# The last stage of criss-cross attention: seven block products for two row groups in place of eight

### What does this kernel compute?

```
q = x @ Wq + bq;  k = x @ Wk + bk;  v = x @ Wv + bv      # x: (8, 96, 96, 512); q, k: 64 channels; v: 512
sv = einsum('bhwc,bgwc->bhwg', q, k), -1e30 where h == g  # along the column
sh = einsum('bhwc,bhuc->bhwu', q, k)                      # along the row
a  = softmax(concatenate([sv, sh], -1));  av, ah = a[..., :H], a[..., H:]
y  = einsum('bhwg,bgwc->bhwc', av, v) + einsum('bhwu,bhuc->bhwc', ah, v)
out = y * gamma + x                                       # all float32
```

### What does the change do?

Two groups (rows of 4) form a pair; call them left and right. The 512 channels in and the 512 channels out are each cut in two halves, so that a pair is a product of 2x2 blocks, eight block products in the code before. The new code makes seven block products from sums and differences of blocks, and accumulates them in two PSUM chains (ALPHA and BETA, two banks each) which VectorE reads seven times a pair (`read_sum`). Four of the seven weight blocks are sums made by GpSimd in stage B. Of four operand sums a pair, VectorE makes t1 and t2, GpSimd t4 and t3; all are 128x768. `mixed` is laid out by group, channel block, row and column, and the row part is added in place. The splits are made per product and half, ScalarE adds the bias to x ahead of the read, x and the output are moved in halves of a group, and there is one `pt_rows` in place of two, its transposes landing in a bank of the row mixing.

```diff
-    mixed = Place(nc, SBUF_BASE, kq_at).tensor("mixed", [P, KC, W, H])
+    mixed = Place(nc, SBUF_BASE, kq_at).tensor("mixed", [P, GR, KC, R, W])
...
+    A12, A11, S1, S2, S3, S4, A22 = range(7)
     c = Place(nc, kq_at, free_at)
...
+    PRODUCTS = ((A12, BETA, True), (A11, ALPHA, True), (S1, BETA, True), (S2, ALPHA, False), (S3, ALPHA, False),
+                (S4, BETA, False), (A22, ALPHA, False))
+    N = len(PRODUCTS)
...
+    def operand(p, q):
+        if q == 2:
+            return whole(t1)
+        half, side = ((1, 0), (0, 0), None, (0, 0), (0, 1), (1, 1), (1, 0))[q]
+        return part(p, half, side)
+    def operand_lo(p, q):
+        if q < 2:
+            return whole(op_lo[q])
+        if q == 2:
+            return whole(t1_lo)
+        half, side = (None, None, None, (0, 0), (0, 1), (1, 1), (1, 0))[q]
+        return part_lo(p, half, side)
...
+    def turned_bank(g):
+        return B_PT if g == 1 else C_Z[0]
+    W_STEPS = {FIRST_W_V: (A12, A11), FIRST_W_V + 1: (S1, A22), FIRST_W_V + 2: (S2, S3), FIRST_W_V + 3: (S4,)}
+    W_ORDER = [q for i in sorted(W_STEPS) for q in W_STEPS[i]]
+    W_COUNT = len(W_ORDER)
...
+        def sum_weights():
...
+            nc.gpsimd.tensor_tensor(w_sum[S1][:, :, :], w_part(0, 1), w_part(1, 1), ALU.add).then_inc(w_sum_made, 1)
+            pool.wait_ge(w_sum_made, 1)
+            nc.gpsimd.tensor_tensor(w_sum[S2][:, :, :], w_sum[S1][:, :, :], w_part(0, 0), ALU.subtract).then_inc(w_sum_made, 1)
+            nc.gpsimd.tensor_tensor(w_sum[S3][:, :, :], w_part(0, 0), w_part(0, 1), ALU.subtract).then_inc(w_sum_made, 1)
+            pool.wait_ge(w_sum_made, 2)
+            nc.gpsimd.tensor_tensor(w_sum[S4][:, :, :], w_part(1, 0), w_sum[S2][:, :, :], ALU.subtract).then_inc(w_sum_made, 1)
...
+        def sum_operands(p):
+            pool.wait_ge(t2_made, p + 1)
+            pool.wait_ge(op_lo_made, N * p + 2)
+            nc.gpsimd.tensor_tensor(operand(p, 6), part(p, 1, 0), operand(p, 3), ALU.subtract).then_inc(t4_made, 1)
+            nc.gpsimd.tensor_tensor(operand(p, 4), part(p, 1, 1), part(p, 0, 1), ALU.subtract).then_inc(t3_made, 1)
+        normalise_rows(0)
+        normalise_rows(1)
+        for p in range(PAIRS):
+            if p < PAIRS - 1:
+                normalise_rows(2 * p + 2)
+                normalise_rows(2 * p + 3)
+            sum_operands(p)
...
-        def project_v(g):
...
+        def product(p, q):
...
+            weight, chain, first = PRODUCTS[q]
+            n = p * N + q
+            pe.wait_ge(op_hi_made, n + 1)
+            if n == 0:
+                pe.wait_ge(wv_lo_made, W_COUNT)
+                pe.wait_ge(col_kept[2], GC)
+            if n == 1:
+                pe.wait_ge(col_kept[0], GC)
+                pe.wait_ge(col_kept[1], GC)
+            reads = {0: 3 * p, 2: 3 * p + 1, 5: 3 * p + 2} if chain == BETA else {1: 4 * p, 3: 4 * p + 1, 4: 4 * p + 2, 6: 4 * p + 3}
+            if reads[q]:
+                pe.wait_ge(beta_read if chain == BETA else alpha_read, reads[q])
+            hi = op_hi[n % HI]
+            lo = operand_lo(p, q)
+            for m in range(KH):
                 cols = slice(m * P, (m + 1) * P)
-                for k in range(KC):
-                if m == 0:
-                for k in range(KC):
+                y = banks[chain][:, m, 0:TOK]
+                for k in range(KH):
+                    nc.tensor.matmul(y, w_hi[weight][:, k, cols], hi[:, k, :], start=first and k == 0, stop=False, skip_group_check=True)
+                    nc.tensor.matmul(y, w_lo[weight][:, k, cols], hi[:, k, :], start=False, stop=False, skip_group_check=True)
+            pe.wait_ge(op_lo_made, n + 1)
+            for m in range(KH):
+                cols = slice(m * P, (m + 1) * P)
+                y = banks[chain][:, m, 0:TOK]
+                for k in range(KH):
+                    last = nc.tensor.matmul(y, w_hi[weight][:, k, cols], lo[:, k * TOK:(k + 1) * TOK], start=False, stop=k == KH - 1,
+                                            skip_group_check=True)
+                last.then_inc(product_made, 1)
...
-        pipeline(GR, [(1, within(mix_rows, 1, GR)), (2, within(turn_p_rows, 2, GR)), (0, project_v)])
+            nc.tensor.matmul(bank[B_Z[0]], w_hi[A12][:, 0, 0:P], whole(w_hi[A12]), start=True, stop=True)
+        mix_rows(1)
+        for p in range(PAIRS):
+            more = p < PAIRS - 1
+            product(p, 0)
+            if more:
+                turn_p_rows(2 * p + 2)
+            product(p, 1)
+            if more:
+                mix_rows(2 * p + 2)
+            product(p, 2)
+            if more:
+                turn_p_rows(2 * p + 3)
+            product(p, 3)
+            if more:
+                mix_rows(2 * p + 3)
+            product(p, 4)
+            product(p, 5)
+            product(p, 6)
...
-        def split_mix_high(g):
...
+        def split_high_half(p, q):
+            n = p * N + q
+            if q in (0, 1):
+                act.wait_ge(row_added, 4 * p + 2)
+            elif q == 5:
+                act.wait_ge(row_added, 4 * p + 4)
+            else:
+                act.wait_ge({2: t1_made, 3: t2_made, 4: t3_made, 6: t4_made}[q], p + 1)
+            if n >= HI:
+                act.wait_ge(product_made, 2 * (n - HI + 1))
+            nc.scalar.copy(whole(op_hi[n % HI]), operand(p, q)).then_inc(op_hi_made, 1)
+        def add_bias(b, p):
+            if b == 0 and p == 0:
+                act.wait_ge(bias_out_made, 1)
+            act.wait_ge(xo_loaded[b], (p + 1) * 16)
+            for m in range(KH):
+                nc.scalar.activation(xo[b][:, m, :], xo[b][:, m, :], ACT.Identity, bias=bias_of(b, m)).then_inc(xo_biased[b], 1)
...
+        def add_part(g, h, at):
+            for r in (2 * h, 2 * h + 1):
+                dve.wait_ge(row_mixed[r], g + 1)
+            rows = mixed[:, g, :, 2 * h:2 * h + 2, at].rearrange("c k r w -> c r k w")
+            return nc.vector.tensor_tensor(rows, banks[2 + h][:, :, 0:KC * W].rearrange("c r (k w) -> c r k w", k=KC)[:, :, :, at],
+                                           rows, ALU.add)
...
-        def split_mix_low(g):
...
+                dve.wait_ge(wv_lo_made, W_COUNT)
+            for h in range(R // 2):
+                add_part(g, h, slice(W - S if g == 0 else 0, W)).then_inc(row_added, 1)
+        def split_low_half(p, q):
+            n = p * N + q
+            dve.wait_ge(op_hi_made, n + 1)
+            if 2 <= q <= 5:
+                dve.wait_ge({2: t2_made, 3: t4_made, 4: t3_made, 5: t3_made}[q], p + 1)
+            nc.vector.tensor_tensor(operand_lo(p, q), operand(p, q), whole(op_hi[n % HI]).bitcast(FP32), ALU.subtract).then_inc(op_lo_made, 1)
+        def read_sum(p, q):
+            chain = PRODUCTS[q][1]
+            b = (LEFT_1, LEFT_1, RIGHT_2, RIGHT_1, RIGHT_2, RIGHT_1, LEFT_2)[q]
+            dve.wait_ge(xo_biased[b], KH * (p + 1))
+            if q == 1:
+                dve.wait_ge(beta_read, 3 * p + 1)
+            if q == 4:
+                dve.wait_ge(beta_read, 3 * p + 2)
+            if q == 5:
+                dve.wait_ge(alpha_read, 4 * p + 2)
+            if p == PAIRS - 1 and q == N - 1:
+                for m in range(KH):
+                    dve.wait_ge(product_made, 2 * (p * N + q) + m + 1)
+                    nc.vector.tensor_tensor(xo[b][:, m, :], banks[chain][:, m, 0:TOK], xo[b][:, m, :], ALU.add).then_inc(alpha_read, 1)
+            else:
+                dve.wait_ge(product_made, 2 * (p * N + q + 1))
+                nc.vector.tensor_tensor(xo[b][:, :, :], banks[chain][:, :, 0:TOK], xo[b][:, :, :], ALU.add).then_inc(
+                    beta_read if chain == BETA else alpha_read, 1)
+        def make_t1(p):
+            dve.wait_ge(row_added, 4 * (p + 1))
+            if p >= 1:
+                dve.wait_ge(product_made, 2 * (N * (p - 1) + 3))
+            nc.vector.tensor_tensor(operand(p, 2), part(p, 0, 1), part(p, 0, 0), ALU.subtract).then_inc(t1_made, 1)
+        def make_t2(p):
+            dve.wait_ge(t1_made, p + 1)
+            dve.wait_ge(op_lo_made, N * p + 2)
+            nc.vector.tensor_tensor(operand(p, 3), part(p, 1, 1), operand(p, 2), ALU.subtract).then_inc(t2_made, 1)
+        add_rows(0)
+        split_low_half(0, 0)
+        split_low_half(0, 1)
+        add_rows(1)
+        make_t1(0)
+        make_t2(0)
+        for p in range(PAIRS):
+            more = p < PAIRS - 1
+            read_sum(p, 0)
+            read_sum(p, 1)
+            split_low_half(p, 2)
+            if p:
+                split_low_half(p, 3)
+            if more:
+                add_rows(2 * p + 2)
+            if not p:
+                split_low_half(p, 3)
+            read_sum(p, 2)
+            split_low_half(p, 4)
+            read_sum(p, 3)
+            split_low_half(p, 5)
+            split_low_half(p, 6)
+            if more:
+                add_rows(2 * p + 3)
+            read_sum(p, 4)
+            if more:
+                split_low_half(p + 1, 0)
+                make_t1(p + 1)
```

(122 more changed lines are left out.)

145 lines of the change are left out of this document (67 added, 78 removed).

### What did one profiled run look like?

One profiled execution on the slowest core, in us unless ns is written; L12 is line 12 of the kernel. 1 busy time (PEld: TensorE's weight loads), 2 busy tenths in 40 slices (PEclk: granted clock), 3 DMA queues, 4 the chain that ended last, 5 costly groups with the idle time before them and its releaser, 6 DMA issues.

```text
span 482.8 us, 16008 instructions; the slowest of 8 cores (475.7 to 482.8 us)
## 1 busy us (share of the span) xinstructions
PE 467.2 (97%) x5906; PEld 433.6 (90%) x5906; DVE 323.0 (67%) x529; ACT 194.6 (40%) x605; POOL 102.0 (21%) x133
## 2 busy tenths in 40 slices
PE   8999999889999989699999999999999999999997
PEld 4799998578898978699999999999999999999997
DVE  3899998878787763465666666666555666666662
ACT  4599997778787884211111111111111111111110
POOL 6444444944444101000000001100010100000000
PEclk9999999999999998799999999999999999999999
DMA  7999995848888899667788778876787878788433
GB/s 208 322 304 319 293 300 182 194 126 211 205 210 208 190 222 215 170 170 220 219 220 221 208 209 217 229 211 206 212 220 211 238 208 220 209 222 225 162 132 132
DMA packets 33627, 103.81 MB, mean 215 GB/s; under 512 B 5648, under 2 KB 11792, under 8 KB 33552
## 3 DMA queue, kind: packets, MB, share of 16 engines
q1 hardware_dynamic: 33552, 102.78, 77.1%
HBM read 80.35 MB, written 22.41 MB: 213 GB/s over the span
## 4 chain that ended last, share of the span: by engine, by line
PE 89%; DMA 3%; issue 2%; DVE 2%; POOL 1%; SPq 1%; ACT 0%; DVEq 0%; ACTq 0%; POOLq 0%
PE bank L589 14%; PE bank L668 14%; PE bank L669 14%; PE bank L673 14%; PE bank L576 13%; PE bank L468 4%; PE bank L492 3%; PE bank L485 3%; PE bank L488 3%; PE bank L503 3%; PE bank L521 2%; DMA xa<-xt 2%; DMA xc<-x 1%; POOL k_cols L448 1%; POOL q_cols L447 1%
## 5 line engine op out<-in xcount | busy, mean ns | idle before, releaser
L668 PE MATMUL bank<-mix_hi,w_v_hi 128*128 128x384 f32 x384 | 131.5, 342 | 0.0
L669 PE MATMUL bank<-mix_hi,w_v_lo 128*128 128x384 f32 x384 | 129.1, 336 | 0.0
L943 DVE TENSOR_TENSOR mix_sum<-bank,mixed 128x384 f32<-128x384 f32 (+2 forms) x100 | 76.0, 821 | 50.7 <-PE bank L589 50.5
L576 PE MATMUL bank<-pt_cols,xc 128*64 128x96 f32 x1536 | 75.7, 254 | 7.4 <-issue 5.5
L673 PE MATMUL bank<-mix_lo,w_v_hi 128*128 128x384 f32 x384 | 82.3, 335 | 0.0
L576 PEld LDWEIGHTS bank<-pt_cols,xc 128*64 128x64 f32 x1536 | 68.1, 141 | 13.2 <-issue 9.2
L986 DVE SCALAR_TENSOR_TENSOR xo<-bank,bias_out,xo 128x384 f32<-128x384 f32 x96 | 56.9, 612 | 30.7 <-PE bank L673 30.7
L458 POOL TENSOR_TENSOR e_in<-e_in,factor_t 96x384 f32<-96x384 f32 x24 | 21.7, 904 | 261.8 <-DMA e_in<-row_exps 235.5
L762 ACT COPY pt_rows<-bank 128x288 f32<-128x288 f32 x24 | 9.6, 401 | 158.5 <-PE bank L468 158.5
L668 PEld LDWEIGHTS bank<-mix_hi,w_v_hi 128*128 128x128 f32 x384 | 72.1, 188 | 0.1
L669 PEld LDWEIGHTS bank<-mix_hi,w_v_lo 128*128 128x128 f32 x384 | 72.2, 188 | 0.0
(11 more groups left out here) (67 smaller groups left out, 524.9 us busy)
## 6 DMA issues: line engine op xcount, KB each, us to landing
xc<-x SPq DMA_DIRECT2D x96, 192.0 KB, 4.3
xr<-x SPq DMA_DIRECT2D x96, 192.0 KB, 5.2
xo<-xt SPq DMA_DIRECT2D x24, 768.0 KB, 7.2
out<-xo SPq DMA_DIRECT2D x23, 768.0 KB, 4.3
xa<-xt SPq DMA_DIRECT2D x22, 768.0 KB, 10.7
row_exps<-e_rows SPq DMA_DIRECT2D x24, 144.0 KB, 4.0
e_in<-row_exps SPq DMA_DIRECT2D x24, 144.0 KB, 4.7
xa<-xt SPq DMA_DIRECT2D x8, 192.0 KB, 5.6
```

The lines of the kernel that those rows point to most:

```text
L576: last = nc.tensor.matmul(bank[B_Z[s]][at:at + MIX_COLS, k * H:(k + 1) * H], xc[n % XC][:, k * P + at:k * P + at + MIX_COLS], pt_cols[i % ...
L668: nc.tensor.matmul(y, w_v[0][:, k, cols], mix_hi[g % 2][:, k, :], start=k == 0, stop=False)
L669: nc.tensor.matmul(y, w_v[1][:, k, cols], mix_hi[g % 2][:, k, :], start=False, stop=False)
L943: return nc.vector.tensor_tensor(mix_sum[g % 2][:, :, cols], bank[C_Z[r]][:, 0:KC * W].rearrange("c (k w) -> c k w", k=KC)[:, :, at], mixe ...
```

### What were the times without the change?

| | |
|---|---|
| time, median of 3 runs | 484.95 us (484.2 to 485.66) |
| the profiled execution: its own time | 484.32 us |
| its span on the slowest core, core 5 | 482.8 us (all cores: 475.7 to 482.8) |
| busy: TensorE, VectorE, ScalarE, GpSimd | 467.2, 323.0, 194.6, 102.0 us |
| share of TensorE in the chain of waits that ended last | 89% |
| mean granted TensorE clock, core 5 | 0.988 |
| DMA | 103.81 MB, mean 215 GB/s |

### Faster or slower?

The edit hardly moved the run time (-0.39%).

| | before | after |
|---|---|---|
| time, median of 20 runs each | 484.75 us | 482.31 us (479.03 to 485.99) |
| ratio, 95% interval | | 0.9961 [0.9944, 0.9978] |
| cores of the profiled execution | 475.7 to 482.8 us | 469.1 to 481.2 us |
| busy on the slowest core: TensorE, VectorE, ScalarE, GpSimd | 467.2, 323.0, 194.6, 102.0 us | 449.6, 387.9, 290.9, 152.8 us |

A forecast was written before the change was run, and what follows sets the result against it. The prediction took TensorE to bound stage C before, with VectorE coming level after the change. 485 us less 18 us in stage C plus 2 us given back made 469, rounded to 468 us, range 460 to 480.

The forecast's parts named there:

- the period near 22 us: Stage C: each pair was to take near 22 us, 1.5 us less over 12 pairs, 18 us gained.
- the 0.6 us of stalls a pair: Stage C: TensorE's waits for reads and sums, lifting a pair from 21.4 us of its own work to near 22 us.
- the 17 us forecast: Whole kernel: the net gain forecast, from 485 us to 468 us.
- TensorE bounds stage C before: Stage C, old kernel: TensorE busy for all 11.80 us of a group's period, VectorE for 7.28 us.
- 12 of 96 matmuls fewer: Stage C projection: each pair loses 12 of 96 matmuls, 2.1 us, so TensorE's period falls from about 23.5 to 21.4 us.
- the ceiling: Stage C: the most that fewer projection matmuls could save, 25 us over 12 pairs.
- The saving counted for 12 pairs: Stage C: the gain of 1.5 us a pair was taken for all 12 pairs, 18 us.
- The add in line: Stage C, VectorE: 768 columns in 1.0 us, where the strided add took 0.85 us for 384; about 20 us a pair.
- Stage B and the start give back 1 to 3 us: Strided copies into `mixed`, seven split weights for four, and a later first product at the first pair cost 1 to 3 us.
- The way to the slower side: Stage C: add at 1.7 us, GpSimd's sums slowing VectorE to 24 us a pair; about 494 us; slower had chance 0.09.

### Why was the prediction wrong?

The main cause: of the 20 us that TensorE could have been spared in stage C (the part with the row mixing and the projection), most came back as stalls, because two things that follow TensorE ran out of slack at once. VectorE works 18.2 us of a pair (two groups of four rows) that takes 21.75 us where nothing is late, in a strict order. And the four half-group buffers of x go through VectorE's read of the PSUM chain into them, store, load and bias in turn, with every store's completion awaited on SyncE's one queue. Where a load came late, ScalarE made the next high part late, VectorE stood behind it, and TensorE waited for VectorE's next read. Taking away the buffers' waits alone gave 473.7 us, shortening VectorE's reads alone 474.8 us, both 468.0 us, where the changed kernel takes 479 to 482 us and the kernel before 482.4 to 484.8 us.

The step that failed is the period near 22 us for every pair and every core, and in it the 0.6 us of stalls a pair. That term was sized by VectorE's amount of work alone and put the store, wait, load and bias behind each read at nothing. With these waits taken away the time, 473.7 us, is inside the range of 460 to 480 us. Even so it is only 8.7 us below its kernel before, half of the 17 us forecast.

Point by point:

- TensorE bounds stage C before: right. It was busy for all of 272.6 us on the slowest core, and had the same 272.5 to 273.4 us on every core.
- 12 of 96 matmuls fewer, and 21.4 us a pair as TensorE's own pace, from 23.5 us: the pace was right, the saving somewhat high. With both limits lifted a pair took 21.47 us. Before, it was 23.3 us and not 23.5, so a pair could give 1.8 us and not 2.1. The largest saving seen in stage C was 272.6 - 252.5 = 20 us, where the ceiling was put at 25.
- The saving counted for 12 pairs: wrong for the last. It has no row mixing behind which VectorE can work, and TensorE sat idle for 2.2 us in it (0.3, 0.7 and 1.2 us) on every core, with the buffers' waits and without. That is as much as its 12 matmuls save.
- The add in line takes about 1.0 us for 768 columns, VectorE about 20 us a pair: right in kind, somewhat high. The add took 0.95 us and VectorE 18.2 us a pair.
- A period near 22 us on all cores, so 18 us gained: wrong, as said above. Pairs without a delay took 21.75 us, even less than forecast, but they were 37 of 80 (ten pairs on each of eight cores). In 24 of 80 VectorE waited for a late high part of ScalarE, and these pairs took 22.1 to 26.4 us. On the profiled slowest core the stage took 272.3 us where it took 272.6 us, an average of 23.2 us for each of the 11 mixing pairs; on the quickest core 259.8 us, 22.1 us (17 us taken off for the last pair in both). SyncE waited 52 to 88 us for stores, ScalarE's bias 18 to 48 us for loads, TensorE sat idle for 6 to 15 us. Behind the longest idle stretches on the slowest core, 2.67 and 2.59 us, the granted clock fell to 0.66 over 4.6 us and 0.79 over 8 us.
- The median core gained 7.6 us in stage C (272.6 to 265.0), the slowest core 0.3 us. The prediction spoke of one period for all cores. The waits for stores and loads differed from core to core, and the time is that of the slowest.
- Stage B and the start give back 1 to 3 us: right. The copies became 0.3 to 0.4 us longer each, and the first product starts 2.0 us later on the median core.
- The way to the slower side, the add at its old price and GpSimd's sums slowing VectorE: the first half did not happen, 0.95 us and not 1.7. The second half did, in a smaller measure. In the first pair the low part of t1, one of VectorE's two operand sums, took 4.4 to 5.2 us in place of 0.95 on six of the eight cores, beside GpSimd's two sums. Later these sums ran beside VectorE's reads of PSUM, which stayed at 0.96 us or less. But GpSimd's scaling of the row weights held t1 for 0.6 us in 19 of 80 pairs, and nearly all of these took 22.4 us: the delay passed to TensorE whole. On the core with the shortest waits for stores all that the pairs lost, 6.3 us, stood in its seven pairs with a held t1. The forecast of 468 us had put this at nothing.

What stays open: why GpSimd met t1 in 19 pairs of the changed kernel and in 5 without the buffers' waits; so a part of that kernel's gain of 5 to 7 us may come from there. No kernel with another order on VectorE, or with GpSimd's scaling moved, was run. Nor is it shown by how much making the high parts ahead of the bias on ScalarE helps by itself.

### What carries over to other kernels?

When work is taken from the bounding engine, price not only the busy time of the next engine but each loop that closes behind it: count the buffers, and lay the duration of every store, wait and load of the loop against the new period. Four buffers that are stored and loaded again on one in-order queue cost 52 to 88 us of waiting for stores in a stage where the old kernel had 14 to 28 us. An input load can go into memory that is already dead: here the part of `mixed` whose products had ended took nearly all of these waits away and gave about 6 us. And where TensorE's next product stands behind VectorE, a GpSimd instruction that delays VectorE by 0.6 us can lengthen the whole period by 0.6 us, as it did here. Last, where the metric is the slowest core, a change that turns a compute limit into a DMA wait should be judged by the spread of the cores: it was 1 us in this stage and became 12.5 us.

### What did the runs show of the hardware?

- A copy of 384 columns from PSUM to SBUF took 0.47 us on ScalarE and 0.56 us on VectorE when it wrote in line, 0.84 and 0.85 us when it wrote with a stride of 384 bytes. The two engines differ when writing in line and take the same when striding.
- A strided read in an add cost as much: 0.85 us for 384 columns, against 0.95 us for 768 in line over two banks.
- The store of 384 KB (3 KB a partition) completed 5.2 to 6.4 us after its issue where the queue went store, load, store, load, and the load behind it took 7.3 us, at a DMA share of 0.8 to 0.9. The Trainium skill, "Perfetto Trace Analysis", section "Per-instruction lifecycle: what the profiler-reported window actually captures", says that the semaphore of a DMA that writes to HBM can come surprisingly late, since it waits for the write to be confirmed. No run here shows it: none parts the confirmation from the transfer, and the stores were no slower than the load.
- TensorE's clock fell after a stall of only 2.67 us: 1.00 granted up to its end, 0.66 in the 4.6 us after it, 0.98 in the next 8 us. Within the 4.6 us it was 0.97 up to 349 us and 0.50 from 349 to 352, which is 1.2 of 2.4 GHz. On core 1 it fell after a stall of 1.84 us, before the row mixing at 221.0: 0.80 from 220 to 222 us, 0.50 from 222 to 224, 1.00 again from 226.
- A VectorE instruction of 768 columns with both operands in SBUF takes 0.95 us. Begun while one of GpSimd's was under way, it took up to 1.6 us, and 4.4 to 5.2 us beside two sums of 1.8 us each. Where VectorE's had begun first it kept its 0.95 us, and GpSimd's scaling of the row weights took up to 1.5 us in place of 0.82 (on core 4, 0.96 us from 359.07 and 1.51 us from 359.20). VectorE's instructions of this size with an operand in PSUM stayed at 0.96 us or less.
